# Attention scores by row groups of 32 rows and one head each, instead of block-diagonal keys and queries

**Trace summary.** One profiled execution on the slowest core, in us unless ns is written; L12 is line 12 of the kernel. 1 busy time (PEld: TensorE's weight loads), 2 busy tenths in 40 slices (PEclk: granted clock), 3 DMA queues, 4 the chain that ended last, 5 costly groups with the idle time before them and its releaser, 6 DMA issues. The chain is left out here.

```text
span 517.0 us, 8306 instructions
## 1 busy us (share of the span) xinstructions
PE 398.4 (77%) x2565; PEld 270.2 (52%) x2566; DVE 355.4 (69%) x776; ACT 233.2 (45%) x546; POOL 250.8 (49%) x183
## 2 busy tenths in 40 slices
PE   3868856767777771599957989886999999999870
PEld 2845523544446561266636834365756656666540
DVE  3467688999999973156544467977777776667662
ACT  3244366424734011267732712311466676666550
POOL 0040057998998913612236999955178611111210
PEclk9969976888989995599996999987899999999995
DMA  8923000230531043432106455561582221111004
GB/s 257 320 81 108 1 1 20 91 112 22 215 112 42 5 168 113 119 135 62 56 32 166 167 198 199 205 240 34 148 323 84 71 77 36 36 42 37 19 24 110
DMA packets 26834, 55.42 MB, mean 107 GB/s; under 512 B 4577, under 2 KB 15873, under 8 KB 26625
## 3 DMA queue, kind: packets, MB, share of 16 engines
q1 hardware_dynamic: 16208, 42.07, 24.3%
q10 hardware_dynamic: 8288, 8.12, 5.8%
q0 software_dynamic: 2304, 4.80, 2.8%
HBM read 48.33 MB, written 10.42 MB: 114 GB/s over the span
## 5 line engine op out<-in xcount | busy, mean ns | idle before, releaser
L413 PE MATMUL ps<-big 128*128 (+8 forms) x1409 | 263.1, 328 | 64.4 <-DVE big L1279 29.9
L413 PEld LDWEIGHTS ps<-big 128*128 128x128 bf16 (+4 forms) x1409 | 144.2, 114 | 140.1 <-issue 47.4
L1113 POOL DMA_INDIRECT by_token<-big,tag_to x28 | 27.9, 998 | 120.5 <-DVE big L1353 79.1
L1077 POOL TENSOR_TENSOR big<-big 128x1536 bf16<-128x1536 f32 (+3 forms) x34 | 71.3, 2098 | 22.0 <-DVE xn L1207 12.0
L1129 POOL TENSOR_TENSOR big<-big 128x1152 f32<-128x1152 f32 x23 | 60.4, 2626 | 38.3 <-DVE big L1279 33.1
L1279 DVE TENSOR_TENSOR_SCAN big<-big,ps 128x576 f32<-128x576 f32 x48 | 64.9, 1353 | 6.3 <-ACT big L898 0.6
L1390 DVE TENSOR_TENSOR big<-ps,big 128x256 bf16<-128x256 f32 x87 | 36.9, 424 | 43.8 <-ACT big L974 43.8
L413 PE MATMUL ps<-big,ident 128*128 128x288 f32 x192 | 58.3, 454 | 0.5 <-DVE big L1312 0.5
L898 ACT ACTIVATE big<-big,negA 128x280 f32<-128x280 f32 x96 | 42.3, 516 | 29.7 <-DVE big L1279 29.7
L974 ACT ACTIVATE big<-ps 128x256 bf16<-128x256 f32 x87 | 33.6, 386 | 45.3 <-DVE ps L1385 34.3
L941 ACT ACTIVATE big<-ps 128x512 bf16<-128x512 bf16 x87 | 52.2, 600 | 2.4 <-PE ps L638 2.4
(11 more groups left out here) (158 smaller groups left out, 413.9 us busy)
## 6 DMA issues: line engine op xcount, KB each, us to landing
big<-in_ex SPq DMA_DIRECT2D x9, 768.0 KB, 4.8
land<-in_ex SPq DMA_DIRECT2D x18, 384.0 KB, 3.2
big<-in_ex SPq DMA_DIRECT2D x9, 576.0 KB, 5.8
big<-in_ex SPq DMA_DIRECT2D x8, 512.0 KB, 3.9
land<-in_ex SPq DMA_DIRECT2D x16, 256.0 KB, 2.7
big<-sorted ACTq DMA_DIRECT2D x31, 129.0 KB, 2.1
big<-in_ex SPq DMA_DIRECT2D x8, 384.0 KB, 4.8
sorted<-in_blank SPq DMA_DIRECT2D x1, 2709.0 KB, 11.6
```

The lines of the kernel that those rows point to most:

```text
L413: return nc.tensor.matmul(o_, l, r, start=start, stop=stop)
L1077: link(PV.tensor_tensor(wpair[L][:, e, lo:hi, 0], wf32[L][:, e, lo:hi], wpair[L][:, e, lo:hi, 1], ALU.subtract))
```

**Old kernel.**

| what | before |
|---|---|
| time, median of 3 (lowest to highest) | 519.71 us (519.63 to 521.58) |
| profiled execution: its time, its span | 519.23 us, 517.0 us |
| whole span, busy: PE, DVE, ACT, POOL | 398.4, 355.4, 233.2, 250.8 us |
| queries, keys, values, 282.0 to 298.5 us: PE, DVE, ACT, POOL busy | 16.17, 5.85, 10.87, 15.58 us; granted PE clock 1.00 |
| attention loop, 298.5 to 317.2 us: the same | 16.32, 13.01, 3.44, 17.79 us; clock 1.00 |
| attention loop, 317.2 to 343.4 us: the same | 21.70, 23.78, 8.05, 21.58 us; clock 0.98 |
| norm, routing and sorting, 343.4 to 372.0 us: the same | 23.27, 21.73, 6.96, 9.44 us; clock 0.78 |
| second experts, 372.0 to 517.0 us: the same | 122.23, 96.39, 85.87, 47.53 us; clock 0.96 |

**Computes.**

```python
def _L1_attn_ref(x, w_qkv, w_proj):        # x: 16 x 36 x 192, N_HEAD = 12, D = 16
    ...
    qkv = x @ w_qkv
    q, k, v = jnp.split(qkv, 3, axis=-1)
    ...
    att = jnp.einsum('bhqd,bhkd->bhqk', q, k) * scale
    att = jax.nn.softmax(att, axis=-1)
    y = jnp.einsum('bhqk,bhkd->bhqd', att, v)
    y = y.transpose(0, 2, 1, 3).reshape(B, T, C)
    return y @ w_proj
```

**Patch.** The scores of each head become a product of their own, with 32 contraction rows (the head's partitions of qT and kT), and the four heads of a set write to banks 0 to 3 of PSUM, the three sets side by side in a bank. One reduction per group takes all 12 maxima, one addition per group makes the queries (qz, not block-diagonal), and the negated maxima land in spare columns of bank 0. The turned scores are made in two parts of six heads (banks 4 and 5), with one exponential for each part. The block-diagonal keys, their 12 ScalarE instructions and the clearing of qbd go. The loop keeps NG + 3 turns, with another order in a turn: the queries of a group are now made in the turn of its scores, behind the division of the group three turns back, and the turned scores follow in the next turn. The sums of the next group wait for the division's end (yT_done). The wait ahead of the loading of late experts is moved; early, which counts the experts loaded ahead, is 6 before and after.

```diff
--- before.py
+++ after.py
@@ -208,13 +208,9 @@
         kT = carve(HA * T).rearrange("p (a t) -> p a t", a=HA)
         vaug = carve(NG * NH * 32).rearrange("p (g h d) -> p g h d", g=NG, h=NH)
         zm = carve(2 * P).rearrange("p (r m) -> p r m", r=2)
-        pT = carve(3 * HG * GT).rearrange("p (r f) -> p r f", r=3)
-
-        qbd = carve(2 * HA * HG * GT).rearrange("p (r a j t) -> p r a j t", r=2, a=HA, j=HG)
+        pT = carve(3 * 2 * HA * GT).rearrange("p (r j f) -> p r j f", r=3, j=2)
+        qz = carve(2 * HA * GT).rearrange("p (r a t) -> p r a t", r=2, a=HA)
         assert o <= Y0 + L0.experts * L0.cols
-        kbd_at = Y0 - HA * HG * T
-        kbd = big[:, kbd_at:Y0].rearrange("p (a j t) -> p a j t", a=HA, j=HG)
-
 
         class Tiles:
             def __init__(self, at, top):
@@ -238,7 +234,7 @@
         tl = (Tiles(Y0 - tiles_cols, 1), Tiles(Y0 + L1.cols, 2))
         shared = carve(NT * D, TP).rearrange("p (n d) -> p n d", n=NT)
 
-        early = min(Y0 - tiles_cols, kbd_at) // L1.cols
+        early = (Y0 - tiles_cols) // L1.cols
         wr = sb("wr", [KP, 2, KC, E])
         rb = sb("rb", [TP, 2, E])
         cst = sb("cst", [TP, 8 + EXP_MAX + E * E + L1.tiles + 2 * NT])
@@ -386,7 +382,7 @@
             sp.wait_ge(sem("mo_mm"), NT)
             load_experts(1, range(early))
             clear(1)
-            sp.wait_ge(sem("s_mm"), NG * HA)
+            sp.wait_ge(sem("h_new"), 3 * NT)
             load_experts(1, range(early, LATE))
             sp.wait_ge(sem("tx_mm1"), 2)
             load_experts(1, range(LATE, L1.experts))
@@ -744,67 +740,74 @@
             pe.wait_ge(sem("qk_done"), 4 * HA)
             pe.wait_ge(sem("v_done"), NG)
 
-            def scores(g, aa):
-
-                G, n = group_tokens(g), HA * g + aa
-                pe.wait_ge(sem("kbd_done"), aa + 1)
-                ge(pe, sem("max_done"), n - 1)
-                c = slice(g * GT, g * GT + G)
-                mm(ps[0:G, n % 2, 0:HG * GT].rearrange("p (j t) -> p j t", j=HG)[:, :, 0:G], qT[:, aa, c],
-                   kbd[:, aa, :, c], True, True).then_inc(sem("s_mm"), 1)
+            def head_rows(j):
+
+                return slice(32 * j, 32 * j + 32)
+
+            def scores(g):
+
+                G = group_tokens(g)
+                ge(pe, sem("qz_done"), g)
+                for aa in range(HA):
+                    for j in range(HG):
+                        r, c = head_rows(j), slice(g * GT, g * GT + G)
+                        last = mm(ps[0:G, j, aa * GT:aa * GT + G], qT[r, aa, c], kT[r, aa, c], True, True)
+                last.then_inc(sem("s_mm"), 1)
 
             def minus_maxima(g):
 
                 G = group_tokens(g)
-                pe.wait_ge(sem("max_done"), HA * (g + 1))
-                ge(pe, sem("qbd_done"), g)
-                mm(ps[:, 5, 0:G], zm[0:G, g % 2, :], ident[0:G, 0:G], True, True).then_inc(sem("zm_mm"), 1)
-
-            def scores_turned(g, aa):
-
-                G, n = group_tokens(g), HA * g + aa
-                pe.wait_ge(sem("qbd_done"), g + 1)
-                ge(pe, sem("p_done"), n - 2)
-                mm(ps[0:G, 2 + n % 3, 0:HG * GT].rearrange("p (j t) -> p j t", j=HG)[:, :, 0:G],
-                   kT[:, aa, g * GT:g * GT + G], qbd[:, g % 2, aa, :, 0:G], True, True).then_inc(sem("st_mm"), 1)
-
-            def weighted(g, aa):
-
-                G, n = group_tokens(g), HA * g + aa
+                pe.wait_ge(sem("max_done"), g + 1)
+                mm(ps[:, 0, HA * GT:HA * GT + G], zm[0:G, g % 2, :], ident[0:G, 0:G], True, True).then_inc(sem("zm_mm"), 1)
+
+            def scores_turned(g, part):
+
+                G, n = group_tokens(g), 2 * g + part
+                pe.wait_ge(sem("qz_done"), g + 1)
+                ge(pe, sem("p_done"), n)
+                for aa in range(HA):
+                    for j in (2 * part, 2 * part + 1):
+                        r = head_rows(j)
+                        last = mm(ps[0:G, 4 + j % 2, aa * GT:aa * GT + G], kT[r, aa, g * GT:g * GT + G],
+                                  qz[r, g % 2, aa, 0:G], True, True)
+                last.then_inc(sem("st_mm"), 1)
+
+            def weighted(g, part):
+
+                G, n = group_tokens(g), 2 * g + part
                 pe.wait_ge(sem("p_done"), n + 1)
-                if aa == 0:
+                if part == 0:
                     ge(pe, sem("yu_done"), g)
-                for j in range(HG):
-                    last = nc.tensor.matmul(ps[32 * j:32 * j + 32, 6, aa * GT:aa * GT + G], vaug[0:G, g, HG * aa + j, :],
-                                            pT[0:G, n % 3, j * G:(j + 1) * G], start=True, stop=True)
+                for aa in range(HA):
+                    for j in (2 * part, 2 * part + 1):
+                        last = nc.tensor.matmul(ps[32 * j:32 * j + 32, 6, aa * GT:aa * GT + G],
+                                                vaug[0:G, g, HG * aa + j, :], pT[0:G, n % 3, j % 2, aa * G:(aa + 1) * G],
+                                                start=True, stop=True)
                 last.then_inc(sem("pv_mm"), 1)
 
             def spread_sums(g):
 
                 G = group_tokens(g)
                 pe.wait_ge(sem("yu_done"), g + 1)
-                ge(pe, sem("sums_read"), g)
+                ge(pe, sem("yT_done"), g)
                 mm(ps[:, 7, 0:HA * GT].rearrange("p (a t) -> p a t", a=HA)[:, :, 0:G], sums, yu[:, g % 2, :, 0:G],
                    True, True).then_inc(sem("sums_mm"), 1)
 
             for it in range(NG + 3):
-                for aa in range(HA):
-                    if it < NG:
-                        scores(it, aa)
-                if it >= 3:
-                    weighted(it - 3, HA - 1)
-                if 1 <= it <= NG:
-                    minus_maxima(it - 1)
-                turned = it - 2 if 2 <= it < NG + 2 else None
-                if turned is not None:
+                turned, summed = it - 1, it - 2
+                if 0 <= turned < NG:
                     scores_turned(turned, 0)
+                if 0 <= summed < NG:
+                    weighted(summed, 1)
+                if it < NG:
+                    scores(it)
+                if 0 <= turned < NG:
                     scores_turned(turned, 1)
+                    weighted(turned, 0)
                 if it >= 3:
                     spread_sums(it - 3)
-                if turned is not None:
-                    weighted(turned, 0)
-                    scores_turned(turned, 2)
-                    weighted(turned, 1)
+                if it < NG:
+                    minus_maxima(it)
             for i in range(NT):
                 pe.wait_ge(sem("yT_done"), -(-(i + 1) * TP // GT))
                 for k in range(HA):
@@ -1007,12 +1010,6 @@
             load(krow_heads, "krow", "attn")
             norm(2)
             act.wait_ge(sem("attn_consts"), 1)
-            for aa in range(HA):
-                act.wait_ge(sem("qk_done"), 2 * (aa + 1))
-                for j in range(HG):
-                    last = nc.scalar.activation(kbd[:, aa, j, :], kT[:, aa, :], ACT.Identity,
-                                                scale=heads[:, j:j + 1])
-                last.then_inc(sem("kbd_done"), 1)
             for g in range(NG):
                 G = group_tokens(g)
                 act.wait_ge(sem("v_mm"), g + 1)
@@ -1021,7 +1018,7 @@
             def outputs(g):
 
                 G = group_tokens(g)
-                act.wait_ge(sem("pv_mm"), HA * (g + 1))
+                act.wait_ge(sem("pv_mm"), 2 * (g + 1))
                 ge(act, sem("yT_done"), g - 1)
                 nc.scalar.activation(yu[:, g % 2, :, 0:G],
                                      ps[:, 6, 0:HA * GT].rearrange("p (a t) -> p a t", a=HA)[:, :, 0:G],
@@ -1029,14 +1026,15 @@
 
             for g in range(NG):
                 G = group_tokens(g)
-                if g >= 1:
-                    outputs(g - 1)
-                for n in range(HA * g, HA * (g + 1)):
+                for part in range(2):
+                    n = 2 * g + part
                     act.wait_ge(sem("st_mm"), n + 1)
                     ge(act, sem("pv_mm"), n - 2)
-                    nc.scalar.activation(pT[0:G, n % 3, 0:HG * G].rearrange("p (j t) -> p j t", j=HG),
-                                         ps[0:G, 2 + n % 3, 0:HG * GT].rearrange("p (j t) -> p j t", j=HG)[:, :, 0:G],
+                    nc.scalar.activation(pT[0:G, n % 3, :, 0:HA * G].rearrange("p j (a t) -> p j a t", a=HA),
+                                         ps[0:G, 4:6, 0:HA * GT].rearrange("p j (a t) -> p j a t", a=HA)[:, :, :, 0:G],
                                          ACT.Exp).then_inc(sem("p_done"), 1)
+                    if part == 0 and g >= 1:
+                        outputs(g - 1)
             outputs(NG - 1)
 
 
@@ -1141,8 +1139,7 @@
             pool.wait_ge(sem("d_mm0"), L0.tiles)
             PV.memset(vaug[:, :, :, DH:DH + 1], 1.0)
             PV.memset(vaug[:, :, :, DH + 1:], 0.0)
-            PV.memset(zm, 0.0)
```

(33 more changed lines are left out.)

**Outcome.** The edit cost 3.2% of the run time.

The changed kernel is slower: 537.13 us, median of 4 runs (534.88 to 539.65), against 520.64 us for the kernel before beside it; the ratio is 1.0324 with a 95% interval of 1.0296 to 1.0352. Its profiled execution took 535.94 us with a span of 534.0 us, 17.0 us more than the 517.0 us before.

What follows compares the result with a forecast made beforehand. VectorE set the old pace (7.12 us); the new order's ring of waits was to give turns of 7.4 to 7.6 us. With +1.5 and about 2 us less, the sum was written as -0.7: 519.0 us, 8 in 10 between 513.5 and 526.0.

Steps and rivals of the forecast that it cites:

- the part of a turn ahead of the division: Attention loop, full turn: TensorE's work 2.0 us, maxima 1.5 and hand-overs 0.1, before 3.3 for the division.
- a turn of 7.4 to 7.6 us: Attention loop: TensorE 2.0, maxima 1.5, hand-overs 0.1, division 3.3, queries 0.5 us in sequence, slightly longer than before.
- TensorE's part from queries to the last score: In a loop turn: six turned, six weighted and twelve score products, 2.0 us if row groups overlap.
- hand-overs: Passing work between engines within a loop turn, counted at 0.1 us.
- the way to slower that I named: Row groups fail to overlap or TensorE loses its 0.98 clock: near 2 us in five turns, 529 us; slower overall 0.30.
- The turns ahead of the first division: The loop's first three turns, without division, were to end about 2 us earlier.
- the three turns with division and queries: Loop turns having both division and queries were to grow slightly, +1.5 us.
- The two terms: Loop: +1.5 us in the three turns with division and queries, about 2 us less in the first three; sum written -0.7.
- Row groups overlap: TensorE's score products: assumed to overlap like four products on separate column groups, 0.39 us together, hardly more than one.
- VectorE's saving: VectorE's loop turn: one query addition for four saves 1.5 us, one reduction 1.5 against 1.8; turn falls to about 5.3 us.
- the removed keys on ScalarE: ScalarE's block-diagonal key work lies where TensorE is full (16.17 of 16.50 us), so removing it changes nothing.

**Why the prediction was wrong.**

The main cause of the outcome is the new order of a turn. A group's queries are now made in the turn of its scores, behind the division, and TensorE cannot start the next turn without them. This closes a ring: queries on VectorE; turned scores, scores and sums on TensorE; maxima and division on VectorE; queries again. The two engines work one after the other, and TensorE does its share at half clock. With the old order put back and all else of the change kept (the moved wait of the expert loads too), the kernel took 521.39 us instead of 537.13; before the change it took 519.86 to 520.64. In the profiled executions the loop, from its first score product to the sums of the last group, took 43.6 us before, 61.5 after, and 40.5 with the old order put back. The 3.1 us that the row groups gain there are lost again behind the loop, mostly in the projection and in normalisations beside GpSimd's splitting.

- **The step that failed** is the part of a turn ahead of the division. I forecast a turn of 7.4 to 7.6 us: 2.0 for "TensorE's part from queries to the last score", 1.5 for the maxima, 0.1 of hand-overs, then 3.8 for division and queries. It lasted 11.01 us: 7.72 from the queries to the end of the sums, where I had 3.6 to the start of the division, and 3.29 of division and queries. TensorE's part to the last score took 4.06 us (328.14 to 332.20) at 0.50, not 2.0. And TensorE's whole part up to the sums, not the maxima, decides when the division starts (the maxima end at 333.71 us, the reciprocal starts at 335.86). That TensorE could lose its clock stood only in the way to slower that I named, as near 2 us in five turns and 529 us.
- **The turns ahead of the first division were forecast the wrong way.** Of the 17.9 us by which the loop grew, 7.3 arose there (first reciprocal 25.5 us behind the first score product, against 18.2 before), where I counted 2 us saved; 9.9 in the three turns with division and queries, where I counted 1.5 more; 0.7 behind them. The ring is closed without a division too, through the maxima: queries followed each other after 7.59 us at a clock of 0.50, and after 5.55 us with unused products of 128 rows added to TensorE's turn, which kept the clock at 1.00 there. (The two terms, 1.5 more and 2 less, make 0.5 less and not the 0.7 that I wrote; that is nothing beside the miss.)
- **At a clock of 1.00 the forecast turn would nearly have held, partly by luck.** In the run with unused products the scores were ready for the maxima 2.34 us behind the queries (312.04 to 314.38 us), where I had 2.0, and the sums 4.5 us behind them less the unused products (317.39 less 312.04 less 0.87). With 3.29 us of division and queries that gives, as an estimate, a turn of 7.8 us. But the maxima end 3.85 us behind the queries, so at full clock too the sums come last: the part ahead of the division was too short by 0.9 us, and the rest too long by 0.5. No full turn at 1.00 was measured.
- **How much of it is the clock:** with unused products keeping it at 1.00 but for one lapse, the kernel took 526.25 us, 10.9 less, with TensorE's extra work included. In the profiled executions 7.0 us of it lie in the loop, 3.7 behind it, where the projection ran faster, and 1.2 ahead of it, where the kernels do not differ. The shares overlap and do not add up: opening the ring gives back 15.7 us, holding the clock 10.9, and adding the queries ahead of the division, which takes the division out of the ring, 6.4 (530.74 us).
- **Row groups overlap, as forecast.** In a burst of unused products put ahead of the loop of before, 40 sets of four products of 32 rows took 8.14 us, 0.20 us a set, near the 0.18 us that I estimate for a single product of 108 columns, as a quarter of the 0.72 us of one with 432 in a second burst behind it (41 records in 14.86 us). The Trainium skill's page "TensorEngine Tiling (Array Packing)", section "Key Properties", says that different tiles can load weights and multiply in parallel; this trace agrees.
- **VectorE's saving was right and worth nothing.** One reduction of 1.51 and one addition of 0.49 us replaced 1.82 and 1.96 us, but VectorE no longer set the pace: it stood idle 20.1 us ahead of the maxima and 13.7 us ahead of the reciprocals, waiting for TensorE. That the removed keys on ScalarE cost nothing came out as forecast: the first score product starts at 299.38 us, against 299.04.
- **Why the clock falls:** not from the kind of product alone. That burst, 480 records of 32-row products, ran at 1.00 throughout, and the block-diagonal products of 128 rows, put into the new order (550.65 us), lost the clock too, as in a wait of 5.16 us. It goes with TensorE's waits for VectorE, which the ring makes; with unused products in these waits the clock was kept but for one lapse. The Trainium skill's page "TensorE: Matmul & The Clock Gate", section "HAM oscillation — how this bites in real kernels", describes a loop whose waits for data between short bursts throttle TensorE again and again. The new order with the old products shows the like, with waits for VectorE: the clock is 1.00 over 331 to 336 us, 0.67 and 0.56 to 345, 1.00 to 348.7 and 0.50 over 352 to 356. What exactly decides stays open: the kernel before kept 1.00 across a wait of 1.60 us (306.03 to 307.63), the kernel after lost it in one of 1.72 us. After it, from 309.5 to 324.8 us, TensorE's records fill 14.68 of 15.30 us and the clock still stays at 0.50; with the queries ahead of the division and waits near 0.6 us in the full turns it stayed there too. With the row groups in the old order the clock fell as well, but came back within the loop (0.50 over 307.0 to 319.9 us, 0.97 over 319.9 to 336.0).

**What to carry to other kernels.**

When a change shortens the busiest engine's work but also makes a later stage wait for it in the same turn, draw the ring of waits and add up both engines' shares along it: here 7.1 us of one engine became 3.3 plus 7.7 of two. Count the turns without the last stage as well: the ring can close there too. Size TensorE's share at half clock too whenever the new order gives it a wait in each turn. And take a faster form of products and a new order of the loop as two changes: here the first was harmless and the second cost 15.7 to 30.8 us.

**What the runs showed of the hardware that was not expected.**

- The granted clock can stay at 0.50 for some 60 us while the records show TensorE mostly busy: from 302 to 361 us in the changed kernel (43.48 of 59.00 us busy), and over 302 to 356 us, 43.44 of 54.00 us busy, with the queries added ahead of the division.
- Six products on two row groups took 0.82 us at a clock of 1.00 (12 records), as long as twelve products on four row groups (24 records, 0.83 us): here half the row groups gave half the rate.
- A VectorE multiplication with both inputs in SBUF, 0.49 us by itself, took up to 3.05 us while GpSimd split weights; the addition of the same shape with one input in PSUM stayed at 0.48 to 0.50 us in every kernel that had it.
